# The last mixture of experts of a two-layer decoder: norm and routing by halves of the tokens, input weights loaded expert by expert

## The chip, the cores and the metric

The kernel runs on one core of a Trainium2 chip. The metric is the device time of one execution of the whole program in microseconds (us), the median of several runs.

## What is computed

The program is a decoder of two layers on 1024 tokens of width 128: attention by fast weights, cross attention and a mixture of 160 experts, then a state-space layer, cross attention and a mixture of 8 experts. The change is in the last of these six parts, which is this (`_layernorm` has no weights, eps 1e-5):

```python
x = x + _L1_ffn_ref(_layernorm(x), ...)

def _moe_linear(x, router_w, expert_w):          # 8 experts, the 2 best of each token
    logits = x @ router_w.T
    vals, idx = jax.lax.top_k(logits, 2)
    probs = jax.nn.softmax(vals, axis=-1)
    combine = einsum('tk,tke->te', probs, one_hot(idx, 8))
    return sum over e of combine[:, e:e + 1] * (x @ expert_w[e].T)
g = _moe_linear(xt, router_gate, w_gate)         # 128 -> 512
u = _moe_linear(xt, router_up, w_up)             # 128 -> 512
inter = silu(g) * u
d = _moe_linear(inter, router_down, w_down)      # 512 -> 128
```

All of it is in 32-bit floats.

## The kernel before, in words

The six parts run one after the other, each in a block of its own with a barrier at its end; `moe1_stage` (its instructions have names that begin with `g_`) is the last. The tokens stay in SBUF as `x`, eight tiles of 128 tokens. The order of each engine's work is written out by hand, one function for each engine, and semaphores with constant counts tie them together.

SyncE issues five loads on one queue: the three small router arrays, all input weights (`w_in`, 4 MB: 128 rows of 8 experts x gate and up x 512 floats, 32 KB in a row) and the down weights (2 MB).

VectorE takes the statistics of all eight tiles (`norm_statistics`, L56 to L61), GpSimd raises the variance to the power -1/2 (L2946), VectorE applies the norm (`norm_apply`, L67). TensorE transposes the eight tiles into banks 0 and 1 of PSUM (L2975), ScalarE copies them to `xnT` (L2953). TensorE multiplies each tile by both routers into bank 2 (L2980), ScalarE copies the logits (L2955). VectorE then finds the weights of the two best experts of all tiles for gate and up in one go: `weights_of_two` (L2923 to L2933, with an exponential on ScalarE, L2957) and L3042 to L3048, which end in `comb`.

The main loop goes over the eight tiles. A tile has 16 products (8 experts, gate and up in turn), which TensorE writes to banks 0 to 3 in rotation (`products`, L2992); product n waits until the mix n - 4 has read its bank. A product appears in the trace as two matmuls of 512 columns. VectorE multiplies each by the token's weight and adds it to `gate` or `up` (`mix`, L3060 for the first, L3062 for the others). ScalarE applies silu after the last gate (L2961), VectorE multiplies (`multiply`, L3069), TensorE transposes (`turn`, L2999), ScalarE copies (L2965), TensorE makes the down router's logits (L3005) and the down products (L3013), and VectorE routes and combines (L3074 to L3087) into `x`. TensorE and VectorE do the products and mixes of the next tile between these steps. Before the loop TensorE does the 16 products of the first tile and waits for the down weights; the first mix needs `comb`, which is why the third product waits for the logits to be copied from bank 2.

Of the kernel before, what the change touches and what calls it, by code (L numbers as in the profile page):

```python
# [16 lines left out]
P = 128  # L17
TOKENS = 1024
TILES = TOKENS // P
# [7 lines left out]
ALU = mybir.AluOpType  # L27
ACT = mybir.ActivationFunctionType
# [24 lines left out]
def norm_statistics(nc, step, x, stats, moments, eps, variance):  # L53

    for t in range(TILES):
        ins = nc.vector.bn_stats(stats[:, t, :], x[:, t, :])  # L56
    step(ins)
    for t in range(TILES):
        ins = nc.vector.bn_aggr(moments[:, t, :], stats[:, t, :])
    step(ins)  # L60
    return nc.vector.tensor_scalar(variance, moments[:, :, 1], eps, None, ALU.add)  # L61


def norm_apply(nc, x, moments, rstd, out):

    for t in range(TILES):
        ins = nc.vector.tensor_scalar(out[:, t, :], x[:, t, :], moments[:, t, 0:1], rstd[:, t:t + 1],  # L67
                                      ALU.subtract, ALU.mult)
    return ins
# [2808 lines left out]
E1, I1 = 8, 512  # L2878
# [3 lines left out]
def moe1_stage(nc, k, d):  # L2882

    with ExitStack() as ctx:
        sb = lambda name, shape, dt=F32: ctx.enter_context(nc.sbuf_tensor("g_" + name, shape, dt))
        sem = lambda name: k.semaphore("g_" + name)
        B = [ctx.enter_context(nc.psum_tensor(f"g_b{i}", [P, 512], F32)) for i in range(8)]
        x, ident = k.x, k.ident
        w_in = sb("w_in", [P, E1, 2, I1])
        w_down = sb("w_down", [P, IC, E1 * D])  # L2890
        routers, router_down = sb("routers", [P, 2 * E1]), sb("router_down", [P, IC, E1])
        iota = sb("iota", [P, E1])
# [13 lines left out]
        silu, inter, interT = sb("silu", [P, I1]), sb("inter", [P, I1]), sb("interT", [P, IC, P])  # L2906
        logits_d = sb("logits_d", [P, 1, E1])
        y = [sb(f"y{i}", [P, D]) for i in range(2)]
        names = ("load w_in_loaded w_down_loaded dve to_pow from_pow xn tr xT_all logits_mm logits_sb diffed exped in_mm "
                 "mixed silu_done inter_done i_tr iT rd_mm down_mm ddiff dexp y_done").split()  # L2910
        S = {n: sem(n) for n in names}
        LOADS = 3
        ITEMS = 2 * E1

# [20 lines left out]
        with nc.Block() as block:  # L2935
            @block.sync
            def _(sp):
                for dst, src in ((routers[:], d.f1_routers), (router_down[:], d.f1_router_down), (iota[:], d.iota8)):
                    sp.dma_start(dst, src).then_inc(S["load"], 16)  # L2939
                sp.dma_start(w_in[:], d.f1_w_in).then_inc(S["w_in_loaded"], 16)  # L2940
                sp.dma_start(w_down[:], d.f1_w_down).then_inc(S["w_down_loaded"], 16)

            @block.gpsimd
            def _(e):
                e.wait_ge(S["to_pow"], 1)
                nc.gpsimd.tensor_tensor(rstd[:], var[:], mhalf[:], ALU.pow).then_inc(S["from_pow"], 1)  # L2946

            @block.scalar
            def _(e):
                A = nc.scalar.activation  # L2950
                for j in range(2):
                    e.wait_ge(S["tr"], j + 1)
                    A(xnT[:, 512 * j:512 * j + 512], B[j][:], ACT.Copy).then_inc(S["xT_all"], 1)  # L2953
                e.wait_ge(S["logits_mm"], 1)
                A(logits[:].rearrange("p a b -> p (a b)"), B[2][:, 0:2 * TILES * E1], ACT.Copy).then_inc(S["logits_sb"], 1)  # L2955
                e.wait_ge(S["diffed"], 1)
                A(ediff[:], diff[:], ACT.Exp).then_inc(S["exped"], 1)  # L2957
                for t in range(TILES):
                    e.wait_ge(S["mixed"], ITEMS * t + ITEMS - 1)
                    need(e, S["inter_done"], t)  # L2960
                    A(silu[:], gate[1][:], ACT.Silu).then_inc(S["silu_done"], 1)  # L2961
                    e.wait_ge(S["i_tr"], t + 1)
                    need(e, S["down_mm"], 2 * t)
                    need(e, S["rd_mm"], t)
                    A(interT[:].rearrange("p c t -> p (c t)"), B[4][:], ACT.Copy).then_inc(S["iT"], 1)  # L2965
                    e.wait_ge(S["ddiff"], t + 1)
                    A(ediff[:, 0:1], diff[:, 0:1], ACT.Exp).then_inc(S["dexp"], 1)

            @block.tensor
            def _(e):  # L2970
                T = nc.tensor
                e.wait_ge(S["xn"], 1)
                for j in range(2):
                    for t in range(4):
                        ins = T.transpose(B[j][:, P * t:P * t + P], xn[:, 4 * j + t, :], ident[:])  # L2975
                    ins.then_inc(S["tr"], 1)
                e.wait_ge(S["load"], 16 * LOADS)
                e.wait_ge(S["xT_all"], 2)
                for t in range(TILES):
                    ins = T.matmul(B[2][:, 2 * E1 * t:2 * E1 * t + 2 * E1], xnT[:, P * t:P * t + P], routers[:],  # L2980
                                   start=True, stop=True)
                ins.then_inc(S["logits_mm"], 1)
                e.wait_ge(S["w_in_loaded"], 16)

                def products(t, items):
                    if t == TILES:
                        return
                    for n in items:
                        if (t, n) == (0, 2):
                            e.wait_ge(S["logits_sb"], 1)  # L2990
                        need(e, S["mixed"], ITEMS * t + n - 3)
                        T.matmul(B[n % 4][:], xnT[:, P * t:P * t + P], w_in[:, n // 2, n % 2, :], start=True, stop=True)\  # L2992
                            .then_inc(S["in_mm"], 1)

                def turn(t):
                    e.wait_ge(S["inter_done"], t + 1)
                    need(e, S["iT"], t)
                    for c in range(IC):
                        ins = T.transpose(B[4][:, P * c:P * c + P], inter[:, P * c:P * c + P], ident[:])  # L2999
                    ins.then_inc(S["i_tr"], 1)  # L3000

                def route(t):
                    e.wait_ge(S["iT"], t + 1)
                    for c in range(IC):
                        ins = T.matmul(B[5][:, 0:E1], interT[:, c, :], router_down[:, c, :], start=(c == 0),  # L3005
                                       stop=(c == IC - 1))
                    ins.then_inc(S["rd_mm"], 1)

                def down(t, g):
                    e.wait_ge(S["iT"], t + 1)  # L3010
                    need(e, S["y_done"], 2 * t + g - 1)
                    for c in range(IC):
                        ins = T.matmul(B[6 + g][:], interT[:, c, :], w_down[:, c, 512 * g:512 * g + 512],  # L3013
                                       start=(c == 0), stop=(c == IC - 1))
                    ins.then_inc(S["down_mm"], 1)

                products(0, range(ITEMS))
                e.wait_ge(S["w_down_loaded"], 16)
                for t in range(TILES):
                    products(t + 1, range(0, 5))  # L3020
                    turn(t)
                    products(t + 1, range(5, 8))
                    route(t)
                    down(t, 0)
                    products(t + 1, range(8, 12))
                    down(t, 1)
                    products(t + 1, range(12, ITEMS))

            @block.vector
            def _(e):  # L3030
                V = nc.vector
                step = Steps(e, S["dve"])
                norm_statistics(nc, step, x, stats, moments, 1e-5, var[:]).then_inc(S["to_pow"], 1)
                e.wait_ge(S["from_pow"], 1)
                norm_apply(nc, x, moments, rstd, xn).then_inc(S["xn"], 1)
                e.wait_ge(S["load"], 16 * LOADS)
                e.wait_ge(S["logits_sb"], 1)
                n = 2 * TILES
                weights_of_two(V, step, logits, n, e, S["diffed"], 1, S["exped"], 1)
                by_expert = lambda column: column.to_broadcast([P, n, E1])  # L3040
                for one, at in ((one1, 0), (one2, 1)):
                    ins = V.tensor_tensor(one[:], iota[:].unsqueeze(1).to_broadcast([P, n, E1]),  # L3042
                                          by_expert(wheref[:, :, at:at + 1]), ALU.is_equal)
                step(ins)
                for one, p in ((one1, p1), (one2, p2)):
                    ins = V.tensor_tensor(one[:], one[:], by_expert(p[:].unsqueeze(2)), ALU.mult)
                step(ins)
                step(V.tensor_tensor(comb[:].rearrange("p (a b) -> p a b", b=E1), one1[:], one2[:], ALU.add))  # L3048

                def mix(t, items):  # L3050
                    if t == TILES:
# [39 lines left out]
                            ins.then_inc(S["y_done"], 1)  # L3091
                            e.wait_ge(S["y_done"], 2 * t + g + 1)

                mix(0, range(ITEMS))
                for t in range(TILES):
                    mix(t + 1, range(0, 2))
                    if t == TILES - 1:
# [175 lines left out]
```

## Time and profile before

| | us |
|---|---|
| median of three runs | 2722.06 |
| the three runs | 2716.48, 2722.06, 2723.71 |
| profiled execution | 2724.11 |
| its span, first to last instruction | 2721.9 |
| TensorE busy in it (share of the span) | 2400.1 (88%) |
| VectorE busy | 2046.7 (75%) |
| ScalarE busy | 1530.3 (56%) |
| GpSimd busy | 301.8 (11%) |

Times inside the profile are microseconds from the start of its span. The stage that changes begins at about 2508.4 and runs to the end. An engine's share of busy time is a mean over six different stages; the trace of a stretch says more on what sets the end there.

### The profile page before, as it was taken

The page shows a single profiled execution, that of the slowest core. Times are in us where ns is not written, and L with a number is a line of the kernel's source. Part 1 is how long each engine was busy: PE and PEld are TensorE (multiplying, and loading weights), DVE is VectorE, ACT ScalarE, POOL GpSimd, SP SyncE. Part 2 cuts the span into 40 slices and gives each one's busy share as a digit, 9 for nine tenths or more (in the row PEclk, how much of TensorE's full clock was granted, in tenths as well). Part 3 has the DMA queues.
Part 4 walks back from the last instruction along what each step waited for, and adds up shares of the span by engine and source line. Part 5 has one row for each costly group of instructions (what it writes and reads, how often), then busy time and mean ns, then how long its engine had stood idle before and what let it go on. Part 6 is the DMA issues. An engine that isn't in the chain of part 4 may idle for free. (4 is left out here: it accounts for less than half of the span.)

```text
span 2721.9 us, 34159 instructions
## 1 busy us (share of the span) xinstructions
PE 2400.1 (88%) x10276; PEld 877.3 (32%) x10276; DVE 2046.7 (75%) x3026; ACT 1530.3 (56%) x1859; POOL 301.8 (11%) x333
## 2 busy tenths in 40 slices
PE   6888677999999979999476589999999999997998
PEld 3555411222222224444123123323333332332443
DVE  5676698999995124333797889999999898976775
ACT  5555496777668843333443566667666666653111
POOL 5665500000000000000164000000000000000000
PEclk8898957999999989999688589999999999998998
DMA  5354471221100149999101431022013011111100
GB/s 139 127 169 142 131 109 35 62 66 27 28 24 27 30 114 207 212 224 192 25 0 36 97 95 37 28 63 73 28 32 105 29 29 29 31 36 61 54 0 8
DMA packets 209736, 201.51 MB, mean 74 GB/s; under 512 B 18928, under 2 KB 170005, under 8 KB 208785
## 3 DMA queue, kind: packets, MB, share of 16 engines
q1 hardware_dynamic: 209453, 199.62, 29.0%
q8 instruction: 80, 1.31, 0.2%
q14 instruction: 59, 0.48, 0.1%
q10 hardware_dynamic: 144, 0.10, 0.0%
HBM read 154.77 MB, written 41.42 MB: 72 GB/s over the span
## 5 line engine op out<-in xcount | busy, mean ns | idle before, releaser
L2795 DVE TENSOR_TENSOR y_acc<-y_acc,y_probs 128x1024 f32<-128x1024 f32 x400 | 486.9, 1217 | 35.2 <-ACT y_probs L2483 23.4
L1223 ACT ACTIVATE x_probs<-x_E 128x1024 f32<-128x1024 f32 x408 | 396.7, 1022 | 137.0 <-PE x_E L1283 135.1
L2483 ACT ACTIVATE y_probs<-y_E,y_mask_bias 128x1024 f32<-128x1024 f32 x408 | 433.1, 1111 | 71.2 <-PE y_E L2575 64.7
L1406 DVE TENSOR_REDUCE x_maxima<-x_M 128x1 f32<-128x496 f32 x660 | 411.3, 671 | 27.3 <-PE x_M L1265 17.0
L2584 PE MATMUL y_O<-y_probs,y_values 128*64 128x512 f32 x1632 | 398.5, 609 | 0.0
L2574 PE MATMUL y_E<-y_qa,y_ks 128*128 128x512 f16 x816 | 312.7, 383 | 1.5 <-ACT y_copied L2456 1.2
L2575 PE MATMUL y_E<-y_qb,y_ks 66*128 66x512 f16 x816 | 311.1, 381 | 0.0
L2456 ACT ACTIVATE y_copied<-y_M 128x1024 bf16<-128x1024 f32 (+1 forms) x164 | 162.4, 990 | 211.5 <-PE y_M L2538 211.5
L2733 DVE TENSOR_REDUCE y_maxima<-y_M 128x2 f32<-128x1024 f32 (+2 forms) x195 | 231.3, 1186 | 39.9 <-PE y_M L2538 30.3
L1867 DVE TENSOR_TENSOR f_hidden<-f_act_out,f_spread 128x512 f32<-128x512 f32 x160 | 110.7, 693 | 183.4 <-ACT f_act_out L1701 172.2
L1296 PE MATMUL x_O<-x_probs,x_values 128*32 128x512 f32 x1632 | 218.6, 608 | 0.4 <-ACT x_probs L1223 0.4
L1701 ACT ACTIVATE f_act_out<-f_b 128x512 f32<-128x512 f32 x160 | 95.4, 597 | 195.6 <-PE f_b L1760 195.6
L1283 PE MATMUL x_E<-qs,x_keys 128*128 128x512 bf16 x688 | 185.8, 384 | 6.6 <-ACT x_probs L1223 4.8
L1760 PE MATMUL f_b<-f_xnT,f_weights 128*128 128x512 f32 x320 | 170.3, 615 | 9.8 <-DMA f_weights<-f_w_in 9.8
L2538 PE MATMUL y_M<-y_ks,y_qa 64*128 64x512 f16 (+1 forms) x742 | 145.8, 390 | 27.9 <-DVE y_maxima L2733 23.0
L1765 PE MATMUL f_b<-f_hidden,f_weights 128*128 128x512 f32 x320 | 164.9, 598 | 0.0
L2584 PEld LDWEIGHTS y_O<-y_probs,y_values 128*64 128x64 f32 x1632 | 99.6, 136 | 166.4 <-issue 153.1
L2744 DVE TENSOR_TENSOR y_running<-y_running,y_copied 128x1024 bf16<-128x1024 bf16 x192 | 127.6, 665 | 8.7 <-ACT y_copied L2456 8.4
L1265 PE MATMUL x_M<-x_keys,qs 64*128 64x496 bf16 x298 | 116.9, 392 | 16.4 <-DVE x_maxima L1406 16.4
L2574 PEld LDWEIGHTS y_E<-y_qa,y_ks 128*128 128x128 f16 x816 | 80.0, 98 | 138.6 <-issue 42.3
L2992 PE MATMUL g_b<-g_w_in,g_xnT 128*128 128x512 f32 x256 | 116.9, 602 | 6.2 <-DVE g_gate L3062 3.9
L2538 PEld LDWEIGHTS y_M<-y_ks,y_qa 64*128 64x128 f16 x742 | 35.7, 93 | 262.4 <-DVE y_maxima L2733 166.2
(500 smaller groups left out, 3170.4 us busy)
## 6 DMA issues: line engine op xcount, KB each, us to landing
f_spread<-comb_dram SPq DMA_DIRECT2D x160, 256.0 KB, 6.0
y_values<-v_dram SPq DMA_DIRECT2D x208, 128.0 KB, 2.2
f_weights<-f_w_in SPq DMA_DIRECT2D x80, 256.0 KB, 6.3
v_dram<-a_v_out SPq DMA_DIRECT2D x26, 512.0 KB, 2.6
k_dram<-a_k_parts SPq DMA_DIRECT2D x26, 512.0 KB, 3.3
x_values<-v_dram SPq DMA_DIRECT2D x100, 128.0 KB, 2.2
y_ks<-k_dram SPq DMA_DIRECT2D x75, 128.0 KB, 3.0
v_dram<-a_v_out SPq DMA_DIRECT2D x26, 256.0 KB, 2.0
```

The source lines that it names most:

```text
L1223: nc.scalar.activation(probs[:, n % 2, 2 * g:2 * g + 2, :], psE[:, 2 * g:2 * g + 2, :], ACT.Exp).then_inc(exped, 1)
L1283: ins = T.matmul(psE[:, j, :], key_tile(4 * (u // 2) + j, t), qs[:, u, j, :], start=True, stop=True)
L1296: ins = T.matmul(psO[32 * j:32 * j + 32, :], values[:, i, 32 * j:32 * j + 32], probs[:, n % 2, j, :], start=(t == 0), stop=(t == TILES0 - ...
L1406: V.tensor_reduce(maxima[:, 2 * h + j, qt, c:c + 1], psM[(2 * entry + j) % 3][:, 0:CHUNK0], AX.X, ALU.max).then_inc(max_done, 1)
L1760: T.matmul(gate_ps[i % ITEM_SLOTS][:], weights[:, i, 0:P], xnT[:, HALF * h:HALF * h + HALF], start=True, stop=True).then_inc(gate_mm, 1)
L2483: A(probs[:, i, :], psE[:, 2 * (i % 2):2 * (i % 2) + 2, :].rearrange("p a b -> p (a b)"), ACT.Exp, bias=mask_bias[:, bass.ds(c * TILES_IN_ ...
L2538: ins = T.matmul(out[:, j, 0:width(c)], qa[r, u, j, q0:q0 + P], ks1[r, u // 2 % 2, c * 512 + KVP * j:c * 512 + KVP * j + width(c)], start= ...
L2574: T.matmul(psE[:, 2 * slot + j, :], ks1[:, u // 2 % 2, keys], qa[:, u, j, :], start=True, stop=False)
L2575: ins = T.matmul(psE[:, 2 * slot + j, :], ks2[:, u // 2 % 2, keys], qb[:, u, j, :], start=False, stop=True)
L2584: ins = T.matmul(psO[u % 2][DH1 * j:DH1 * j + DH1, :], values[:, i, DH1 * j:DH1 * j + DH1], probs[:, i, 512 * j:512 * j + 512], start=Fals ...
L2733: V.tensor_reduce(maxima[:, u % 2, :, 2 * g, bass.ds(c, 1)], scores[:, :, 0:width(c)], AX.X, ALU.max)\
L2795: ins = V.tensor_tensor(acc[:, u % 2, :], acc[:, u % 2, :], probs[:, i, :], ALU.add)
```

## The change

The norm and the routing of the first loop are done for tiles 0 to 3 and tiles 4 to 7 apart; the one load of `w_in` becomes eight, each with a semaphore of its own; TensorE does the second half's transposes and logits between products of the first tile; VectorE does the second half's routing between mixes of the first tile. Banks 6 and 7 take the transposes and banks 5 and 4 the logits. ScalarE begins with an exponential of one column whose result is not used. The core of the diff (what is left out is the same work over half of the tiles, in new spelling):

```diff
-                sp.dma_start(w_in[:], d.f1_w_in).then_inc(S["w_in_loaded"], 16)
+                for i in range(E1):
+                    sp.dma_start(w_in[:, i, :, :], d.f1_w_in[:, i, :, :]).then_inc(expert_in[i], 16)
                 sp.dma_start(w_down[:], d.f1_w_down).then_inc(S["w_down_loaded"], 16)
...
             def _(e):                                     # GpSimd
-                e.wait_ge(S["to_pow"], 1)
-                nc.gpsimd.tensor_tensor(rstd[:], var[:], mhalf[:], ALU.pow).then_inc(S["from_pow"], 1)
+                for h in range(2):
+                    mine = slice(4 * h, 4 * h + 4)
+                    e.wait_ge(S["to_pow"], h + 1)
+                    nc.gpsimd.tensor_tensor(rstd[:, mine], var[:, mine], mhalf[:, mine], ALU.pow)\
+                        .then_inc(S["from_pow"], 1)
...
+                A(ediff[:, 0:1], ident[:, 0:1], ACT.Exp)  # ScalarE
+                for h in range(2):
+                    mine = slice(TILES * h, TILES * h + TILES)
+                    e.wait_ge(S["tr"], h + 1)
+                    A(xnT[:, 512 * h:512 * h + 512], B[6 + h][:], ACT.Copy).then_inc(S["xT_all"], 1)
+                    e.wait_ge(S["logits_mm"], h + 1)
+                    A(logits[:, mine, :].rearrange("p a b -> p (a b)"), B[5 - h][:, 0:TILES * E1], ACT.Copy)\
+                        .then_inc(S["logits_sb"], 1)
+                    e.wait_ge(S["diffed"], h + 1)
+                    A(ediff[:, mine], diff[:, mine], ACT.Exp).then_inc(S["exped"], 1)
...
-                e.wait_ge(S["w_in_loaded"], 16)           # TensorE
...
-                        if (t, n) == (0, 2):
-                            e.wait_ge(S["logits_sb"], 1)
+                        if t == 0 and n % 2 == 0:
+                            e.wait_ge(expert_in[n // 2], 16)
                         need(e, S["mixed"], ITEMS * t + n - 3)
...
-                products(0, range(ITEMS))
+                transposes(0)
+                e.wait_ge(S["load"], 16 * LOADS)
+                first_logits(0)
+                products(0, range(0, 2))
+                transposes(1)
+                products(0, range(2, 4))
+                first_logits(1)
+                products(0, range(4, ITEMS))
                 e.wait_ge(S["w_down_loaded"], 16)
+                e.wait_ge(S["logits_sb"], 2)
...
+                for h in range(2):                        # VectorE
+                    mine = slice(4 * h, 4 * h + 4)
+                    ... bn_stats, bn_aggr of the four tiles, var + 1e-5, then_inc(S["to_pow"], 1)
+                for h in range(2):
+                    e.wait_ge(S["from_pow"], h + 1)
+                    ... norm of the four tiles, then_inc(S["xn"], 1)
+                def first_routes(h):
+                    e.wait_ge(S["logits_sb"], h + 1)
+                    ... maxima, difference, then_inc(S["diffed"], 1)
+                    yield
+                    ... max_index, wheref
+                    yield
+                    ... one1, one2 from wheref; wait for exped; p1, p2
+                    yield
+                    ... one1, one2 times p1, p2; comb of the half
+                    yield
+                for _ in first_routes(0):
+                    pass
...
-                mix(0, range(ITEMS))
+                second = first_routes(1)
+                for n in range(ITEMS):
+                    mix(0, range(n, n + 1))
+                    if n in (6, 8, 10, 12):
+                        next(second)
```

`transposes(h)` and `first_logits(h)` are the old transposes and router matmuls for four tiles each, and wait for `xn` and `xT_all` at h + 1.

## Rows read from the trace of the kernel before

**Rows 1.** The page's span

```profile
span 2721.9 us, 34159 instructions
```

**Rows 2.** The chain that ended last, 2440 to 2560: start, length (us), what

```profile
2509.84 13.74 DMA g_w_in<-f_w_in_in
...
2523.62 19.98 PE g_b L2992 x42
2543.61 0.44 PE g_b L2999 x4
...
2546.62 0.79 PE g_b L3005 x8
...
2550.95 3.43 PE g_b L2992 x8
```

**Rows 3.** The timeline from 2508: start, us, engine, line, what

```profile
2508.54 1.64 DVE L56 BATCH_NORM_STATS2 g_stats<-x 128x6 f32<-128x128 f32 x8 [1.16 <-PEq L3142]
...
2510.22 0.64 DVE L59 BATCH_NORM_AGGREGATE g_moments<-g_stats 128x2 f32<-128x6 f32 x8
...
2511.15 1.64 POOL L2946 TENSOR_TENSOR g_rstd<-g_var,mhalf 128x8 f32<-128x8 f32 x1 [5.20 <-DVE g_var L61]
2512.82 2.14 DVE L67 TENSOR_SCALAR g_xn<-x,g_moments,g_rstd 128x128 f32<-128x128 f32 x8 [1.75 <-POOL g_rstd L2946]
...
2515.02 1.97 PE L2975 MATMUL g_b<-ident_sb,g_xn 128*128 128x128 f32 x8 [14.39 <-DVE g_xn L67]
2516.17 0.60 ACT L2953 ACTIVATE g_xnT<-g_b 128x512 f32<-128x512 f32 x1 [22.98 <-PE g_b L2975]
...
2517.76 3.56 PE L2980 MATMUL g_b<-g_routers,g_xnT 128*128 128x16 f32 x16 [0.78 <-ACT g_xnT L2953]
```

**Rows 4.** Two windows: busy of PE, PEld, DVE, ACT, POOL; clock, DMA, GB/s

```profile
2526.00:2527.00 1.00, 1.00 (x2) 0.34 (x1) 0.90 (x5) 0.00 (x0) 0.00 (x0) 0.50 0.12 49
2527.00:2528.00 1.00, 1.00 (x4) 0.38 (x3) 0.93 (x4) 0.00 (x0) 0.00 (x0) 0.97 0.06 25
```

**Rows 5.** The timeline of the stage before, four tiles of its norm

```profile
2501.38 0.87 DVE L2804 BATCH_NORM_STATS2 y_stats<-y_ysum 128x6 f32<-128x128 f32 x4
...
2504.28 1.67 POOL L2400 TENSOR_TENSOR y_rstd<-y_var,mhalf 128x8 f32<-128x8 f32 x1 [19.82 <-DVE y_var L2814]
```

**Rows 6.** DMA issues by line in this stage: KB, us to landing

```profile
g_w_in<-f_w_in_in SPq DMA_DIRECT2D x1, 4096.0 KB, 13.7
g_w_down<-f_w_down_in SPq DMA_DIRECT2D x1, 2048.0 KB, 18.0
...
g_routers<-f_routers_in SPq DMA_DIRECT2D x1, 8.0 KB, 1.6
```

**Rows 7.** The timeline, SyncE's issue of the down weights

```profile
2510.32 0.43 SPq L2941 DMA_DIRECT2D g_w_down<-f_w_down_in  x1
```

**Rows 8.** One window of the first mixture of experts, columns as above

```profile
1000.00:1060.00 60.00, 60.00 (x142) 26.48 (x143) 27.64 (x62) 22.77 (x36) 1.01 (x1) 0.96 0.87 212
```

**Rows 9.** The timeline of VectorE's routing and first mixes

```profile
2521.75 1.19 DVE L2923 MAX8 g_largest<-g_logits 128x8 f32<-128x8 f32 x16 [6.79 <-ACT g_logits L2955]
...
2523.07 0.08 DVE L2927 MATCH_VALUE_LOAD g_where<-g_largest,g_logits 128x8 f32 x1
...
2525.37 0.23 DVE L2929 CAST g_wheref<-g_where 128x128 f32<-128x128 uint32 x1
...
2527.72 0.75 DVE L3060 TENSOR_SCALAR g_gate<-g_b,g_comb 128x512 f32<-128x512 f32 x1
...
2529.71 0.74 DVE L3062 SCALAR_TENSOR_TENSOR g_up<-g_b,g_comb,g_up 128x512 f32<-128x512 f32 x1
```

**Rows 10.** The timeline around the first transposes of inter

```profile
2541.74 0.68 DVE L3069 TENSOR_TENSOR g_inter<-g_silu,g_up 128x512 f32<-128x512 f32 x1
...
2543.45 0.60 PE L2999 MATMUL g_b<-ident_sb,g_inter 128*128 128x128 f32 x4
...
2551.85 0.75 DVE L3062 SCALAR_TENSOR_TENSOR g_gate<-g_b,g_comb,g_gate 128x512 f32<-128x512 f32 x1 [4.43 <-PE g_b L2992]
```

More of the change, by code:

```diff
@@ L2908, in moe1_stage @@
         y = [sb(f"y{i}", [P, D]) for i in range(2)]
-        names = ("load w_in_loaded w_down_loaded dve to_pow from_pow xn tr xT_all logits_mm logits_sb diffed exped in_mm "
+        names = ("load w_down_loaded dve to_pow from_pow xn tr xT_all logits_mm logits_sb diffed exped in_mm "
                  "mixed silu_done inter_done i_tr iT rd_mm down_mm ddiff dexp y_done").split()
         S = {n: sem(n) for n in names}
+        expert_in = [sem(f"expert_in{i}") for i in range(E1)]
         LOADS = 3
@@ L2950, in _ @@
                 A = nc.scalar.activation
[L2951 to L2957, printed above, removed]
+                A(ediff[:, 0:1], ident[:, 0:1], ACT.Exp)
[8 more added lines that the diff above has]
+                    A(ediff[:, mine], diff[:, mine], ACT.Exp).then_inc(S["exped"], 1)
                 for t in range(TILES):
@@ L2971, in _, with transposes, first_logits @@
                 T = nc.tensor
-                e.wait_ge(S["xn"], 1)
-                for j in range(2):
+                def transposes(h):
+                    e.wait_ge(S["xn"], h + 1)
                     for t in range(4):
-                        ins = T.transpose(B[j][:, P * t:P * t + P], xn[:, 4 * j + t, :], ident[:])
+                        ins = T.transpose(B[6 + h][:, P * t:P * t + P], xn[:, 4 * h + t, :], ident[:])
                     ins.then_inc(S["tr"], 1)
[L2977 to L2982, printed above, removed]
-                e.wait_ge(S["w_in_loaded"], 16)
+                def first_logits(h):
+                    e.wait_ge(S["xT_all"], h + 1)
+                    for t in range(4):
+                        ins = T.matmul(B[5 - h][:, 2 * E1 * t:2 * E1 * t + 2 * E1],
+                                       xnT[:, P * (4 * h + t):P * (4 * h + t) + P], routers[:], start=True, stop=True)
+                    ins.then_inc(S["logits_mm"], 1)
                 def products(t, items):
@@ L3032, in _ @@
                 step = Steps(e, S["dve"])
-                norm_statistics(nc, step, x, stats, moments, 1e-5, var[:]).then_inc(S["to_pow"], 1)
-                e.wait_ge(S["from_pow"], 1)
-                norm_apply(nc, x, moments, rstd, xn).then_inc(S["xn"], 1)
-                e.wait_ge(S["load"], 16 * LOADS)
[L3037 to L3048, printed above, removed]
+                for h in range(2):
+                    mine = slice(4 * h, 4 * h + 4)
+                    for t in range(4 * h, 4 * h + 4):
+                        ins = V.bn_stats(stats[:, t, :], x[:, t, :])
+                    step(ins)
+                    for t in range(4 * h, 4 * h + 4):
+                        ins = V.bn_aggr(moments[:, t, :], stats[:, t, :])
+                    step(ins)
+                    V.tensor_scalar(var[:, mine], moments[:, mine, 1], 1e-5, None, ALU.add).then_inc(S["to_pow"], 1)
@@ new lines, in _ @@
+                for h in range(2):
+                    e.wait_ge(S["from_pow"], h + 1)
+                    for t in range(4 * h, 4 * h + 4):
+                        ins = V.tensor_scalar(xn[:, t, :], x[:, t, :], moments[:, t, 0:1], rstd[:, t:t + 1],
+                                              ALU.subtract, ALU.mult)
+                    ins.then_inc(S["xn"], 1)
+                e.wait_ge(S["load"], 16 * LOADS)
+                def first_routes(h):
+                    mine, all_mine = slice(TILES * h, TILES * h + TILES), range(TILES * h, TILES * h + TILES)
+                    e.wait_ge(S["logits_sb"], h + 1)
+                    for g in all_mine:
+                        ins = V.max(largest[:, g, :], logits[:, g, :])
+                    step(ins)
+                    V.tensor_tensor(diff[:, mine], largest[:, mine, 1], largest[:, mine, 0], ALU.subtract)\
+                        .then_inc(S["diffed"], 1)
+                    yield
+                    for g in all_mine:
+                        ins = V.max_index(where[:, g, :], largest[:, g, :], logits[:, g, :])
+                    step(ins)
+                    step(V.tensor_copy(wheref[:, mine, :], where[:, mine, :]))
+                    yield
+                    by_expert = lambda column: column.to_broadcast([P, TILES, E1])
+                    for one, at in ((one1, 0), (one2, 1)):
+                        ins = V.tensor_tensor(one[:, mine, :], iota[:].unsqueeze(1).to_broadcast([P, TILES, E1]),
+                                              by_expert(wheref[:, mine, at:at + 1]), ALU.is_equal)
+                    step(ins)
+                    e.wait_ge(S["exped"], h + 1)
+                    step(V.tensor_scalar(p2[:, mine], ediff[:, mine], 1.0, None, ALU.add))
+                    step(V.reciprocal(p1[:, mine], p2[:, mine]))
+                    step(V.tensor_tensor(p2[:, mine], p1[:, mine], ediff[:, mine], ALU.mult))
+                    yield
+                    for one, p in ((one1, p1), (one2, p2)):
+                        ins = V.tensor_tensor(one[:, mine, :], one[:, mine, :], by_expert(p[:, mine].unsqueeze(2)), ALU.mult)
+                    step(ins)
+                    cols = slice(TILES * E1 * h, TILES * E1 * h + TILES * E1)
+                    step(V.tensor_tensor(comb[:, cols].rearrange("p (a b) -> p a b", b=E1), one1[:, mine, :],
+                                         one2[:, mine, :], ALU.add))
+                    yield
```

## The prediction

> **What bounds the kernel now.** I first read the span on the page [rows 1]. The change sits in the last stage alone, so the shares of busy time, a mean over six stages, decide nothing. The profiled execution took 2724.11 us, 2.2 us more than its span of 2721.9 and 2.05 us above the median of the three timed runs (2722.06); I subtract from 2724.11 and then take 2.05 off.
>
> Second, the chain of waits of the last stage in order of time [rows 2]: the load of the input weights holds it from 2509.84 for 13.74 us, then the matmuls of the first product loop run without a gap for 19.98 us into the first transposes of `inter` at 2543.61. The reader should see that the norm and the first matmuls are not on this chain: the load ends last, at 2523.58.
>
> Third, the timeline of that stretch [rows 3], which says what would be late next if the load were not: the norm ends at 2514.96, transposes and copies follow, the router's logits end at 2521.32, and the routing on VectorE ends with the first mix at 2527.72 [rows 9]. So the load alone holds the products back by only 2.3 us; the rest has to come from the halves.
>
> Fourth, TensorE's clock [rows 4]: the granted clock is 0.50 (the level of 1.2 GHz) until 2527 and 0.97 in the next microsecond. A matmul of 512 columns takes 0.43 us at the upper level (eight in 3.43, [rows 2]) and so 0.86 at the lower; a product is two of them. So the rise came at 2527.0, within the third product, after products without a pause.
>
> **Norm by halves.** Eight bn_stats and aggregates take 1.64 and 0.64 us [rows 3]; in the stage before, four bn_stats take 0.87 [rows 5], so I count a little over half, 1.25 in all, and GpSimd starts 1.05 earlier, at 2510.1. Its power takes 1.64 us, and 1.67 in the stage before with VectorE at work beside it [rows 5], so it ends at 2511.75. I take the same 1.64 for half as many elements; at half of it the norm would gain 0.8 more, an end that I keep for the range. The second half's statistics end on VectorE by 2511.5, under that power; the second power ends at 2513.4. Four applications, half of 2.14 us, take VectorE to 2512.9: 2.1 us earlier than now, and the second half's are done by 2514.6.
>
> **First half on TensorE.** Transposes start at 2512.95. ScalarE's copy started 1.15 us behind the first transpose and took 0.60 [rows 3]; it ends at 2514.7. Eight of sixteen logits matmuls, half of 3.56, run 2514.84 to 2516.6. Products can start then, 7.0 us ahead of 2523.62. The dummy Exp on ScalarE costs nothing: that engine idles for 22.98 us before its first copy [rows 3], over 7 of them in this stage; without that cover it would be about one ScalarE instruction.
>
> **The loads.** SP issues eight transfers for one; issues stand 0.48 us apart (2509.84 in [rows 2], 2510.32 in [rows 7]), so the load of the down weights is issued 7 x 0.48 = 3.4 us later, while the queue is full anyway. An 8 KB load takes 1.6 us to land [rows 6], the 4 MB load 13.74, so an expert takes (13.74 - 1.6)/8 = 1.52 us behind its predecessor: the first lands at 2513.0, the last at 2523.6, the down weights at 2528.3 as now. TensorE wants the first at 2516.6, the last at about 2531.6 and the down weights at 2533.3. Rows of 4 KB instead of 32 KB may move slower. The nearest saturated stretch moves 212 GB/s at 0.87 busy DMA engines [rows 8], in smaller rows; by it an expert takes 2.47 us, the last lands at 2531.2 and the down weights 4.7 later, at 2535.9: TensorE would then wait 2.5 us. The other end is no change. I take no wait and keep 3.5 us of gain as the end for slow loads. Behind the new waits on TensorE stand the second half's transposes and logits, and for these ScalarE and VectorE's second routing; the first two experts have 3.6 and 6 us in hand.
>
> The Trainium skill, "DMA: Bandwidth & Descriptors", section "Bandwidth", has a rule against this: batch DMAs to 1 MiB or more, as each has a fixed cost of about 2 us beside its bytes. By the page (2.0 us plus bytes at 436 GB/s; an estimate of 3.2 us for 512 KB) in series the last expert would land at 2535.4, the down weights at 2540.1, and the sum would be a loss of 0.8 us instead of a gain. Here the down weights, issued 0.48 us behind, landed 4.7 us behind the input weights, 2 MB at over 440 GB/s, with no fixed cost of their own to see [rows 6], which speaks against paying it eight times.
>
> **First tile's products.** From 2516.6: two products at the lower clock, four matmuls of 0.86, 3.44 us, to 2520.05; I take it that the lower level lasts through the first two, as now. Then at the higher level four transposes 0.44 and eight narrow matmuls 0.8 (the same forms in [rows 2]), two products 1.72 and twelve more 10.3. The sixteenth ends at 2533.3. Now it ends ten matmuls of 0.43 ahead of 2543.61, at 2539.3. TensorE alone is 6.0 us earlier.
>
> **Routing by halves on VectorE.** Now the maxima start at 2521.75 and the first mix at 2527.72, 5.97 us [rows 9]. Half the maxima and searches save 0.6 and 1.15, the other nine instructions, mostly fixed cost, 0.45: 3.75 us. It starts 0.4 behind the logits as now, at 2517.0, so the first mix is at 2520.75, and mixes go 0.66 us apart (three in 1.99, [rows 9]): ahead of the fifth product, which wants the first mix. The second routing, 3.75 us in pieces after the mixes 6, 8, 10 and 12, now stands between mixes, where nothing stood. TensorE gives a product each 0.86 us, VectorE regains 0.2 on each, and a product may run four ahead. Step by step: mix 6 at 2525.7, mix 7 at 2527.1, mix 9 at 2529.8, mix 11 at 2532.1, mix 13 at 2534.0 against 2531.7 if nothing stood between. Product 15 waits for mix 11 to end (0.35 us) and the second of the next tile for mix 13 (0.2). So 0.55 us comes back onto the chain; its ends are nothing and all 3.75.
>
> Then the multiply: now it ends 1 us before TensorE wants it (2542.4 against 2543.4, [rows 10]). With the lag it ends at 2538.05, and the transposes are due at 2538.2: just in time. VectorE's lag dies in the 4.43 us for which it idles before 2551.85 [rows 10]; the seven later tiles are as now.
>
> Sum: 6.0 - 0.55 = 5.4 us. 2724.11 - 5.4 = 2718.7, and less 2.05, **2716.7 us**.
>
> **Rivals.** (a) VectorE binds: the second routing goes whole onto the chain. Gain 6.0 - 3.75 = 2.3, 2719.8. For it: the multiply is just in time. Against: four banks, and 0.2 us regained each mix. (b) The clock comes up later, since transposes and narrow logits break the products: two products, transposes and logits more at 0.86, 1.72 + 0.44 + 0.8 = 3.0 us; 2719.7. For it: transposes and logits now pass at the lower level from end to end. Against: there is no pause between them now. (c) The slower side: each transfer pays its 1.6 us in series, 3.1 us an expert. The last lands at 2534.7, the down weights at 2540.9, and TensorE waits for them 1.6 us past the 2539.3 of now: 2723.7, slower than before. It decides once an expert takes over 2.9 us. Against it is the spacing of 4.7 us in [rows 6]. (d) More comes back: no wait for VectorE, a clock that is up two products sooner (1.7 us): gain 7.7, 2714.4. (e) It does nothing since the load still ends last: that would need the first expert to land with the last, 2522; the queue would have to serve all eight at once.
>
> **How the numbers follow.** My forecast 0.62, (a) 0.12, (b) 0.08, (c) 0.05, (d) 0.11, (e) 0.02. Less than 0.3% of 2722 us, 8.2 us, cannot be told from no change by a measurement of this kernel: its three runs reach from 5.6 below the median to 1.7 above. All of the cases lie within 8.2 us. Faster by more needs the spread on top: half of (d), about one in six of my own case, so 0.16; slower by more needs what I did not think of, 0.04; within 0.3%, 0.80. The range: the mechanisms give 2714.4 to 2723.7; with the runs' spread at the lower end I take 2711 to 2723.
>
> **What would show it.** After: the first product at about 2516.6, with the chain no longer through the load; the granted clock up at about 2520; the first mix near 2520.8; idle of TensorE before `g_b` in the products, released by mixes, under 1 us in the first tile; the first transposes of `inter` at 2538.2; the loads of the experts landing one behind the other by 2524, the down weights by 2529; the period of the later tiles unchanged. The forecast is wrong if the first product starts after 2519, if TensorE waits for expert weights or for the down weights, or if the transposes come after 2540.

## The result

The changed kernel took 2712.34 us in the median of 8 runs (2707.44 to 2718.28) and the kernel before 2720.02 in 8 (2716.48 to 2727.00): a ratio of 0.997, 95% interval 0.9955 to 0.9984. The forecast was 5.4 us of gain; the medians lie 7.7 apart. The experiments below put 3.9 to 5.2 us of that on the change; the rest cannot be told from the spread of stages that it does not touch.

The profiled execution took 2711.34 us. Its span is 12.1 us shorter than before [rows 1], and the reader should not take that for the change. Here are the page's span and, in the timeline, the first bn_stats of the changed stage (start, length, engine, line):

```profile
span 2709.8 us, 34189 instructions
```

```profile
2500.70 0.87 DVE L3053 BATCH_NORM_STATS2 g_stats<-x 128x6 f32<-128x128 f32 x4 [1.16 <-PEq L3198]
```

The stage now begins at 2500.70; it began at 2508.54 [rows 3]. So 7.8 of the 12.1 us were gone before the first edited instruction, and the stage itself, to the end of the span, went from 213.36 to 209.10 us: 4.26 us. From here on times are given from that first bn_stats, as "into the stage".

The timeline of the changed kernel, in the order in which the prediction spoke of it:

```profile
2502.27 1.01 POOL L2950 TENSOR_TENSOR g_rstd<-g_var,mhalf 128x4 f32<-128x4 f32 x1 [4.17 <-DVE g_var L3058]
...
2504.66 1.11 PE L2984 MATMUL g_b<-ident_sb,g_xn 128*128 128x128 f32 x4 [11.88 <-DVE g_xn L3062]
...
2508.25 3.76 PE L3001 MATMUL g_b<-g_w_in,g_xnT 128*128 128x512 f32 x4
...
2511.80 1.06 PE L2984 MATMUL g_b<-ident_sb,g_xn 128*128 128x128 f32 x4
...
2512.69 0.75 DVE L3112 TENSOR_SCALAR g_gate<-g_b,g_comb 128x512 f32<-128x512 f32 x1
...
2515.20 0.96 PE L2990 MATMUL g_b<-g_routers,g_xnT 128*128 128x16 f32 x8
...
2516.01 9.84 PE L3001 MATMUL g_b<-g_w_in,g_xnT 128*128 128x512 f32 x22
...
2519.54 0.63 DVE L3071 MAX8 g_largest<-g_logits 128x8 f32<-128x8 f32 x8
...
2521.61 0.08 DVE L3077 MATCH_VALUE_LOAD g_where<-g_largest,g_logits 128x8 f32 x1
...
2525.41 0.75 DVE L3114 SCALAR_TENSOR_TENSOR g_up<-g_b,g_comb,g_up 128x512 f32<-128x512 f32 x1
...
2526.22 5.67 PE L3001 MATMUL g_b<-g_w_in,g_xnT 128*128 128x512 f32 x12 [0.37 <-DVE g_up L3114]
...
2531.72 0.60 PE L3008 MATMUL g_b<-ident_sb,g_inter 128*128 128x128 f32 x4
...
2540.13 0.75 DVE L3114 SCALAR_TENSOR_TENSOR g_gate<-g_b,g_comb,g_gate 128x512 f32<-128x512 f32 x1 [4.43 <-PE g_b L3001]
```

Read against [rows 3]: the power on four columns takes 1.01 us where eight took 1.64; transposes start 3.96 us into the stage (6.48 before), products 7.55 (15.08), first mix 11.99 (19.18). TensorE then works through the first products, and stands still for 0.37 us before 2526.22 until VectorE has mixed. The transposes of `inter` come at 31.02 (34.91 before): 3.89 us earlier, where the prediction had 5.3. VectorE's idle time of 4.43 us is the one of [rows 10]; behind it the order of work is that of the kernel before.

The granted clock, in two windows (columns as in [rows 4]), came up at about 2514.3, where the third product ends and the fourth begins, 6.1 us after the start of the first:

```profile
2513.00:2514.00 1.00, 1.00 (x2) 0.34 (x1) 1.00 (x2) 0.50 (x1) 0.00 (x0) 0.50 1.23 500
2514.00:2515.00 1.00, 1.00 (x3) 0.38 (x2) 0.55 (x2) 0.00 (x0) 0.00 (x0) 0.85 1.03 434
```

The chain of waits over the same products (start, length, what). The first two products, the transposes and most of the third product pass at the lower level. From 2518.87 to 2526.22 the chain runs through VectorE, through its mixes and the pieces of the second routing (two of its lines are shown), and only then back to TensorE:

```profile
2508.41 3.60 PE g_b L3001 x4
2512.01 0.85 PE g_b L2984 x4
2512.87 2.50 PE g_b L3001 x4
2515.36 0.80 PE g_b L2990 x8
...
2518.87 0.75 DVE g_gate L3114
...
2525.41 0.76 DVE g_up L3114
...
2526.22 5.67 PE g_b L3001 x12
```

The loads, with the columns of [rows 6]:

```profile
g_w_in<-f_w_in_in SPq DMA_DIRECT2D x8, 512.0 KB, 6.2
g_w_down<-f_w_down_in SPq DMA_DIRECT2D x1, 2048.0 KB, 14.8
```

The down weights, issued at 2506.11, landed at 2520.9, 20.2 us into the stage (19.8 before). No wait of TensorE for a load is left in the stage.

### The profile page after: what moved, and what is told of

The parts are those of the page before. It is cut to its first block and busy times, and to the rows that moved or that the text cites. A ratio compares the mean times of both kernels' runs of the same rounds, so it can differ in the third digit from the quotient of the medians.

```text
span 2709.8 us, 34189 instructions
## 1 busy us (share of the span) xinstructions
PE 2390.8 (88%) x10276; PEld 872.3 (32%) x10276; DVE 2047.4 (76%) x3037; ACT 1530.6 (56%) x1862; POOL 301.2 (11%) x334
```

## The experiments

Two measures are used beside the ratio. "The stage" runs from its first bn_stats to the end of the span. "The last transposes" is the time from that bn_stats to the transposes of the last tile; it leaves out the last tile's down products, in which the granted clock rises at a different moment in each trace (the tail behind the mark took 18.2 to 19.7 us in the twelve traces). On this second measure the change is worth 3.89 us in the first trace.

### The loads alone

```diff
-                sp.dma_start(w_in[:], d.f1_w_in).then_inc(S["w_in_loaded"], 16)
+                for i in range(E1):
+                    sp.dma_start(w_in[:, i, :, :], d.f1_w_in[:, i, :, :]).then_inc(expert_in[i], 16)
...
-                e.wait_ge(S["w_in_loaded"], 16)
...
+                        if t == 0 and n % 2 == 0:
+                            e.wait_ge(expert_in[n // 2], 16)
```

> Only the load by expert; norm, transposes, logits and routing whole as in the kernel before. The last stage, from its first bn_stats to the end of the span, is 213.4 us in the trace before and 209.1 after. Theory A (each part alone gains nothing): the products start about 2.2 us earlier, but the fifth needs the first mix, and that still waits for the routing of all eight tiles, which ends 19.2 us into the stage as before; stage 213.4 +- 0.4, no gain. Theory B (the load was what held the end, parts add up): the 2.2 us come through, stage 211.2.

Ratio 0.9985 (0.9967 to 1.0002); stage 213.24 us, last transposes 193.77 (193.93 before). Theory A held. The timeline of TensorE shows why:

```profile
2508.48 3.57 PE L2982 MATMUL g_b<-g_routers,g_xnT 128*128 128x16 f32 x16 [0.78 <-ACT g_xnT L2955]
2511.89 6.19 PE L2995 MATMUL g_b<-g_w_in,g_xnT 128*128 128x512 f32 x8
2519.34 6.25 PE L2995 MATMUL g_b<-g_w_in,g_xnT 128*128 128x512 f32 x14 [1.27 <-DVE g_gate L3063]
```

The products start right behind the logits, 12.63 us into the stage instead of 15.08. Four of them (eight matmuls) fill the four banks, and the fifth waits 1.27 us for the first mix of `gate`. That mix starts 19.19 us in, as before. In the trace before, the first mix ended at 2528.47 [rows 9] and the weight load of the fifth product, which waited for it, started just behind it:

```profile
2528.53 0.52 PEld L2992 LDWEIGHTS g_b<-g_w_in,g_xnT 128*128 128x128 f32 x2 [0.34 <-DVE g_gate L3060]
```

So the load of the weights and the routing were due at nearly the same moment, and the chain [rows 2] named only one of them.

### The halves alone

```diff
-                for i in range(E1):
-                    sp.dma_start(w_in[:, i, :, :], d.f1_w_in[:, i, :, :]).then_inc(expert_in[i], 16)
+                sp.dma_start(w_in[:], d.f1_w_in).then_inc(S["w_in_loaded"], 16)
...
-                        if t == 0 and n % 2 == 0:
-                            e.wait_ge(expert_in[n // 2], 16)
+                        if (t, n) == (0, 0):
+                            e.wait_ge(S["w_in_loaded"], 16)
```

> Only the halves; the input weights come as one load of 4 MB, waited for before the first product. Theory A: the first product starts 15.1 us into the stage as before, and the second half's transposes and logits, which TensorE did before the load landed, now stand behind the first products: 1.3 to 2 us on TensorE, and the second routing between the mixes about 1 more; stage 215.5 to 217.5, slower than before. Theory B (parts add up): the halves bring what the loads alone don't, about 2 us, stage 211.5.

Ratio 1.0008 (0.9985 to 1.0030); stage 213.51, last transposes 195.10, 1.2 later than before. Theory B's 2 us did not come; theory A's direction shows in the last transposes, and its size (a stage of 215.5 to 217.5) was missed. The chain of waits:

```profile
2503.20 12.21 DMA g_w_in<-f_w_in_in
2515.45 3.78 PE g_b L2999 x4
2519.23 0.66 PE g_b L2982 x4
2519.89 1.72 PE g_b L2999 x4
2521.61 0.80 PE g_b L2988 x8
```

The load took 12.21 us here and 13.74 in [rows 2], so the products started 1.5 us sooner than I had assumed. With that taken back the last transposes would be 2.7 us later than before, in theory A's range; this is an estimate, as no run has the halves with the slower load. The cost is in the rows: transposes and logits (0.66 and 0.80) stand behind the first products. So neither half of the change gains by itself: -0.2 and +1.2 us on the last transposes, and -3.9 and -4.6 together (two traces). VectorE's `comb` and the weights must both come early for the products to gain.

### The kernel before with eight unused semaphores

```diff
+        spare = [sem(f"spare{i}") for i in range(E1)]
```

> The kernel before with eight more semaphores that nothing uses. In the profiles the stages ahead of the last were 7.8 us shorter after the change, though nothing of them was edited. Theory A: that is the spread from run to run, ratio to before 1.000 +- 0.001, last stage 213.4. Rival: the numbering of semaphores and the layout of the program move the earlier stages: ratio 0.998 to 0.999 with the last stage at 213.4.

Ratio 1.0005 (0.9989 to 1.0020); stage 213.28. Theory A held. How much the untouched stages vary shows in the first mixture of experts, whose weights are loaded all through it. One row from each of three traces, of the kernel before, of the changed one, and of the one with late routing (further below): the line's matmuls, first and last start in the span:

```profile
L1760 PE MATMUL f_b<-f_xnT,f_weights x320: 592/592/1221, 991.4 to 1288.1; 128*128 128x512 f32 x160
```

```profile
L1760 PE MATMUL f_b<-f_xnT,f_weights x320: 592/592/1222, 991.3 to 1282.2; 128*128 128x512 f32 x160
```

```profile
L1760 PE MATMUL f_b<-f_xnT,f_weights x320: 592/592/1223, 989.4 to 1293.0; 128*128 128x512 f32 x160
```

It takes 296.7, 290.9 and 303.6 us with the same code; in the other six full traces 288.6 to 291.6. That is a spread of 15 us, three times what the change is worth. The start of the last stage spreads likewise and does not go with the kernel: 2508.5, 2504.3 and 2499.3 us in the three traces with the old order of the norm (before, this one, the loads alone), and 2500.7 to 2513.9 in the six with the new one.

### The changed kernel once more

No edit.

> The changed kernel once more, for a second trace of it. Theory A: last stage 209.1 +- 0.5 again, ratio to before 0.9975 to 0.999 (the 4.3 us of the stage and spread of the rest). Rival: ratio 0.997 or lower again, with earlier stages shorter again by several us. On the clock: the granted clock came up 6 us after the first product; if it comes up at the same place again, the second half's transposes and logits hold it down; if it comes 2 us earlier or later, it is chance.

Ratio 0.9982 (0.9964 to 0.9999): 4.9 us, with an interval of 0.3 to 9.8. Stage 208.16, 0.4 below theory A's range; last transposes 189.37 (190.04 in the first trace), 4.56 before those of the kernel before. The ratio is in theory A's range. The clock came up 4.7 us after the first product, not 6.1: with the same code not at the same place. The second transposes took 0.85 us on the chain as before, and the two products behind them 1.83, where they had taken 2.50.

### The second routing in an idle place

```diff
-                second = first_routes(1)
-                for n in range(ITEMS):
-                    mix(0, range(n, n + 1))
-                    if n in (6, 8, 10, 12):
-                        next(second)
+                mix(0, range(ITEMS))
...
-                    mix(t + 1, range(2, 10))
+                    mix(t + 1, range(2, 8))
+                    if t == 0:
+                        for _ in first_routes(1):
+                            pass
+                    mix(t + 1, range(8, 10))
```

(The second half's exponential on ScalarE moves behind the first tile's transposed copy.)

> As changed, but VectorE does the second half's routing in one go after the eighth mix of the second tile, where it idles 4.4 us in both traces, and its exponential stands after the first tile's transposed copy. Measure: from the first bn_stats of the stage to the transposes of the last tile, which leaves out the clock at the very end; 193.9 us before, 190.0 and 189.4 in two traces of the changed kernel. Theory A (the routing between the mixes holds TensorE back by about 1.1 us in the first tile, and the idle place is free): 188.6 +- 0.6. Rival (VectorE's work there delays the down routing and comes back): 189.4 or more.

Ratio 0.9984 (0.9966 to 1.0001); last transposes 187.82, stage 206.79. The rival is out; theory A's range was missed by 0.2 us, on the fast side. TensorE's timeline from the second logits on:

```profile
2527.23 0.96 PE L2994 MATMUL g_b<-g_routers,g_xnT 128*128 128x16 f32 x8
2528.04 14.84 PE L3005 MATMUL g_b<-g_w_in,g_xnT 128*128 128x512 f32 x34
2542.71 0.60 PE L3012 MATMUL g_b<-ident_sb,g_inter 128*128 128x128 f32 x4
```

All 34 matmuls run without a gap, 14.67 us from the first to the transposes. In the changed kernel the same 34 took 15.71 (2516.01 to 2531.72): the routing between the mixes cost TensorE 1.0 us. What remains of the 2.2 us against the first trace (190.04) is the clock, which came up 3.7 us after the first product here: second transposes and the two products behind them took 0.46 and 1.72 us on the chain, 1.2 less.

### The second half out of the first tile

```diff
-                products(0, range(0, 2))
-                transposes(1)
-                products(0, range(2, 4))
-                first_logits(1)
-                products(0, range(4, ITEMS))
+                products(0, range(ITEMS))
...
                     turn(t)
...
+                    if t == 1:
+                        transposes(1)
+                    if t == 2:
+                        first_logits(1)
                     products(t + 1, range(5, 8))
```

(With the copies on ScalarE moved to the same tiles, the second routing as above but at t == 2, and bank 5 for these transposes and logits.)

> The second half goes out of the first tile altogether: its transposes stand after those of inter of the second tile, its logits after those of the third, where TensorE waits 0.65 us in every tile, and its routing in VectorE's idle place of the third tile. Theory A: the fifth product starts with the first mix, 12.9 us into the stage (15.3 as changed), the transposes of the first tile come at 27.4 (31.0), and the 1.24 us of transposes and logits are nearly all in idle places: 186.4 +- 0.6 from the first bn_stats to the last tile's transposes, ratio to before 0.997 or lower. Rival (the places are not free): 187.6 or more.

Ratio 0.9959 (0.9944 to 0.9974), median 2709.57 us: the lowest of all. Last transposes 186.57, stage 206.28. Theory A held. TensorE around the two moved pieces:

```profile
2551.21 0.60 PE L3017 MATMUL g_b<-ident_sb,g_inter 128*128 128x128 f32 x4
2551.64 0.60 PE L2993 MATMUL g_b<-ident_sb,g_xn 128*128 128x128 f32 x4
2552.08 1.02 PE L3010 MATMUL g_b<-g_w_in,g_xnT 128*128 128x512 f32 x2
2553.31 1.98 PE L3010 MATMUL g_b<-g_w_in,g_xnT 128*128 128x512 f32 x4 [0.21 <-DVE g_gate L3128]
...
2574.05 0.60 PE L3017 MATMUL g_b<-ident_sb,g_inter 128*128 128x128 f32 x4
2574.49 0.96 PE L2999 MATMUL g_b<-g_routers,g_xnT 128*128 128x16 f32 x8
2575.30 2.84 PE L3010 MATMUL g_b<-g_w_in,g_xnT 128*128 128x512 f32 x6
...
2596.90 0.60 PE L3017 MATMUL g_b<-ident_sb,g_inter 128*128 128x128 f32 x4
2597.34 1.02 PE L3010 MATMUL g_b<-g_w_in,g_xnT 128*128 128x512 f32 x2
2599.01 1.98 PE L3010 MATMUL g_b<-g_w_in,g_xnT 128*128 128x512 f32 x4 [0.65 <-DVE g_gate L3128]
```

In the tile that has neither (the last three lines) TensorE waits 0.65 us for a mix. With the transposes there the wait is 0.21, with the logits none, and the tiles follow each other by 22.84 and 22.85 us all the same.

### Sixteen loads

```diff
-                    sp.dma_start(w_in[:, i, :, :], d.f1_w_in[:, i, :, :]).then_inc(expert_in[i], 16)
+                    for j in range(2):
+                        sp.dma_start(w_in[:, i, j, :], d.f1_w_in[:, i, j, :]).then_inc(expert_in[i], 16)
...
-                            e.wait_ge(expert_in[n // 2], 16)
+                            e.wait_ge(expert_in[n // 2], 32)
```

> As changed, but sixteen loads of 256 KB, in rows of 2 KB, for the input weights. Theory A (loads in one queue overlap their fixed cost, weights are not on the path): no change, 189.7 +- 0.6 on the same measure, and the down weights land by 21 us into the stage, but for the issue of eight more, which ends 4 us later. Rival (each transfer pays its fixed 1.6 us in turn): the last expert lands past 35 us and the stage is 8 us or more longer.

Ratio 0.9968 (0.9954 to 0.9982); last transposes 189.37, stage 207.92. Theory A held. SyncE's issues (start, length) and the load of the down weights with the columns of [rows 6]:

```profile
2503.28 8.48 SPq L2943 DMA_DIRECT2D g_w_in<-f_w_in_in  x16
2512.13 0.56 SPq L2944 DMA_DIRECT2D g_w_down<-f_w_down_in  x1
```

```profile
g_w_down<-f_w_down_in SPq DMA_DIRECT2D x1, 2048.0 KB, 10.8
```

The down weights, issued at 2512.13, landed 10.8 us later, 21 us into the stage, with sixteen transfers ahead of them. At 1.6 us for each in turn the sixteen alone would have taken 26 us; a fixed cost of that size paid in turn is ruled out.

### The stage by itself

The five stages ahead of the last are replaced by a load of the input tokens, so these three kernels time the last stage and leave the rest of the program out. The runs of each lie within 0.8 to 1.6 us of each other.

> Only the last stage of the kernel before, on the input tokens, with the five stages ahead of it left out: a short program, in which a few us can be seen in the run times themselves. From the first bn_stats to the end of the span 213.4 +- 0.5 us as in the full program. It is the base of the next two.

> Only the last stage of the changed kernel, likewise. Theory A (all that the change does is in this stage, and the rest of the 7.7 us between the first medians is spread of the earlier stages): median 4.3 to 5.2 us under that of the stage alone before. Rival (the change is worth the whole 7.7 us): 7 us or more under it.

> Only the last stage, with the second half's transposes, logits and routing in later tiles. Theory A: 7.1 +- 0.6 us under the stage alone before, 2 to 3 under the changed one. Rival (its gain in the full program was spread as well): no more than 1 us under the changed one.

Five runs each: 219.85 us (219.35 to 220.71) for the stage before, 215.62 (215.05 to 215.86) for the changed one, 213.45 (212.69 to 214.27) with the second half out of the first tile. So the change is worth 4.23 us, just under the 4.3 expected, and no run of one kernel reaches those of the other; the rival, 7 us or more, is out. The last version is worth 6.4, just under the 7.1 +- 0.6 expected, and is 2.2 under the changed one. The stage before took 212.41 in its trace, half a microsecond under the range of 213.4 +- 0.5 expected: its tail was shorter, and its last transposes came at 193.72 (189.75 in the changed kernel, 4.0 earlier). The load took 12.2 us in that trace, and the products began 13.55 us into the stage instead of 15.08; the last transposes moved by 0.2, which is the finding of the loads alone once more. The pages' spans:

```profile
span 218.1 us, 1708 instructions
```

```profile
span 213.8 us, 1737 instructions
```

```profile
span 210.9 us, 1740 instructions
```

## Why the prediction was right, and where it was not

**The direction and the mechanism** were right: the products start earlier because norm, routing and weights all come earlier, and part of that is given back in the first tile. The size, 5.4 us forecast, was somewhat high: 4.23 us with the stage by itself, 4.26 and 5.20 in two traces of the full program. That the median came out inside my range is in part luck. At 2712.34 it lies below the 2714.4 that my mechanisms gave as the lowest, and inside only by the 3 us that I had added for the spread of the runs. What the medians show above 4 to 5 us fits the spread of stages that no edit touches; whether some of it belongs to the change in the full program, these runs cannot tell, as the three comparisons of kernels with the changed stage's order (0.9970, 0.9982, 0.9968) have intervals of +- 0.14 to 0.18%.

**A slip in the sum**: my 6.0 us for TensorE alone set a computed end (2533.3) against a measured one (2539.3). By the terms of the sum it is 7.0 - 0.44 - 0.8 = 5.8; the 42 matmuls of [rows 2] took 19.98 us, where the same terms give 19.8.

**Norm by halves**: I took 1.64 us for GpSimd's power on half as many elements and kept half of it as the other end; it took 1.01. Products began 7.5 us sooner (7.4 on the chain), not 7.0.

**The loads**: as worked out. With the input weights in rows of 4 KB the down weights landed 0.4 us later into the stage than before; the end at 212 GB/s of [rows 8] did not come. Eight transfers of 512 KB, and sixteen of 256 KB, cost nothing that shows in the time: the last transposes came at 190.04 and 189.37 us with eight and at 189.37 with sixteen, and no wait of TensorE for a load was left. The fixed cost was not paid one transfer after another, and rival (c) fell with it. So did (e): the first product started 7.55 us into the stage without a wait for a load. The Trainium skill, "DMA: Bandwidth & Descriptors", section "Bandwidth", advises transfers of 1 MiB and more; this trace, with 512 KB in each, shows no loss of time by going below that. The 2.0 us and 436 GB/s of the prediction's estimate stand in the same page of the Trainium skill in the section "Anatomy of one DMA — SWDGE (gpsimd) path", for transfers that GpSimd issues; here SyncE issues them. With 2.0 us for the down weights too, that estimate would have been 2542.2 and not 2540.1; the 20.2 us measured are 2528.7 on the same scale.

**The clock** is a step that missed. I let the lower level last through the first two products, as in the trace before; it lasted 6.1 and 4.7 us from the first product (3.4 in the trace before). On the chain of the first trace the second transposes then took 0.85 us, not 0.44, and the two products behind them 2.50, not 1.72: 1.2 us given back (0.5 in the second trace). Rival (d), a clock that is up sooner, fell with that. Rival (b) had named the lateness, at 3.0 us and with the interleaved work as its reason. That reason is not shown: in the five traces with that order the rise came 6.1, 4.7, 4.7, 4.1 and 3.7 us after the first product, in the four with products alone 5.1, 3.5, 3.5 and 3.4. The two overlap; whether the order adds something stays open. Either way one trace gave me a value where a range was due.

**The second routing on VectorE** is the other term that was mis-sized: 0.55 us forecast, 1.0 measured by taking it away. The sixteenth product, which waits for the twelfth mix, was to come 0.35 us late and came 0.75 late (at 2526.22, where eleven products of 0.86 behind 2516.01 end at 2525.47); two later products lost the other 0.3. No single step is to blame: the seventh mix started 2.86 us behind the fifth product's first matmul, where I had 2.7; from it to the start of the twelfth mix were 6.54 us, where I had 6.4; and that mix took 0.75 us, to which I had given 0.7, with 0.05 more to the product behind it. These add up to the 0.4. Rival (a), the whole 3.75 us, fell, though what it feared is in the trace: for 7.3 us the chain runs through VectorE. TensorE, with products of its own to do meanwhile, lost 1.0 us of them.

With these the sum closes on the mark that it is made for, the transposes: 5.8 + 0.4 for the earlier products - 1.2 for the clock - 0.55 - 0.45 for the routing is 4.0 us for the first trace (3.9 measured), and 4.7 for the second, with 0.5 for the clock (4.6 measured). The 4.26 and 5.20 us of the whole stage hold 0.4 and 0.6 more from the tail, whose length changes from trace to trace.

**The multiply just in time, the lag that dies in the 4.43 us, the later tiles unchanged**: as said, but for a wait of 0.36 us of TensorE's weight load for `inter`; both kernels have 22.85 us from the second tile to the third and on.

**What bounds the kernel** is a reading that failed in part: I read the chain as the load alone holding the end, by 2.3 us, with the routing late next. The loads alone gained 0.2 us on the last transposes and so showed that the end hung on the routing as much; for the sum this made no difference, since the change moved both, but a forecast for the loads alone from that reading (2.3 us) would have failed.

## What to carry to other kernels

When two things are due at the same moment, the chain of waits names one; before costing an edit to it, work out which bank or buffer runs full next and what that waits for. Work that is not needed at once belongs where the steady loop already waits: moved there, transposes, logits and routing left the 22.84 us from tile to tile as they were, while between the first products transposes and logits took 1.7 us of TensorE and the routing held it up for 1.0 more. And a change of a few us in one stage of a long program is measured best with that stage alone, or from a mark inside the stage in the trace.

## What the runs showed of the hardware

GpSimd's power took 1.01 us on four columns and 1.64 on eight; by these two sizes, as an estimate, 0.16 us a column and 0.4 fixed. The granted clock came up from 0.50 to 1.00 between 3.4 and 6.1 us after the first product in nine full traces, and 6.1 and 4.7 us after it in two traces of one and the same kernel. One and the same load of 4 MB landed 12.2, 12.2, 13.5 and 13.7 us after its issue in four traces. Splitting it into eight or sixteen transfers in one queue left the landing of the 2 MB behind it at 20.2 and 21.0 us into the stage, where it had been 19.8.
